# A graph network on one core: VectorE builds the next group's one-hot before the reciprocal and the shift of the norm

## The chip, the cores and the metric

The program runs on one core of one Trainium2 chip. Its engines are TensorE (PE; its weight loads are a row of their own, PEld), VectorE (DVE), ScalarE (ACT), GpSimd (POOL) and SyncE (SP), which here only issues transfers. The metric is the device time of one execution in microseconds (us), lower is better.

## The reference

50,000 nodes with 128 features each pass through four residual layers, each of them `x = x + layer(relu(layernorm(x)))`, over one list of 25,000 edges sorted by target:

```python
h = relu(layernorm(x)); x = x + L0(h)   # messages summed by target, then a GRU cell
h = relu(layernorm(x)); x = x + L1(h)   # relu((h + agg + virtual_node + mean) @ W)
h = relu(layernorm(x)); x = x + L2(h)   # graph attention with four heads
h = relu(layernorm(x)); x = x + L3(h)   # two mean aggregations (SAGE)

def layernorm(x, eps=1e-5):
    m = mean(x, -1); v = var(x, -1)
    return (x - m) / sqrt(v + eps)
```

The change concerns the end of layers L1 and L2. In both, the sums per target must be brought to the rows of all nodes, added to `x`, and the sum normed for the next layer.

## The kernel before

The nodes are padded to 98 groups (`GROUPS`, in the code `Q`) of four tiles of 128 rows; one group is a buffer of 128x512 numbers (256 KB). Edge stages (`edge_sums`, `gat_rows`, `gat_weights`, `gat_sums`) leave sums per target, one column each, in the wide buffer `sums`. Node stages then walk over the 98 groups. The two that norm their result are `gin_nodes` (layer L1, tiles named `gin_...`) and the call `spread_nodes(..., "gn", K["x2"], K["x3"], norm=K["h3"])` (layer L2, tiles named `gn_...`). Two more calls of `spread_nodes`, "s1" and "s2", have no norm.

Within a node stage, for group q:

- GpSimd copies the window of the sums that the group needs (`win`, four copies of 128x128, L1092 and L1661), double buffered.
- TensorE turns the window (`pW`, L1214, L1763). ScalarE copies that from PSUM (`zr`, L1160, L1720).
- VectorE's `places` compares the group's places with the row number and so makes a one-hot matrix `hot` of 128x512 (L1102, L1671). It waits for a transfer of places and for TensorE's `spread` of group q-2, which read the same buffer.
- TensorE's `spread` multiplies `zr` by `hot` (`pB`, L1225, L1775), which puts every sum at its node's row. In gin_nodes it is led by a bias product (L1221).
- VectorE's `result` adds that to x (L1678; in gin_nodes two instructions, L1109 and L1112), and `stats` takes mean and variance (four L1118 or L1684, then four L1124 or L1690, `bn` and `mv`).
- ScalarE takes the root (`sd`, L1167, L1727). VectorE's `scale` makes the reciprocal `rs` (L1132, L1698) and the shift `nm` (L1134, L1700). It waits for `sd`, and for ScalarE to have read the `rs` and `nm` of two groups before.
- ScalarE makes the normed rows (`hn`, tile names gin_hn and gn_h, four instructions, L1175, L1735). In gin_nodes TensorE turns these (`pC`, L1235), ScalarE copies them (`hT`), and TensorE multiplies them by `w_ad` (`pD`, L1244). In "gn" they are stored; their three buffers wait for the store of three groups before.

Each engine runs its own instructions in the order written, and the engines meet through semaphores. What an engine does in its iteration q is written in a loop of its own. VectorE's iteration q handles `scale(q-2)`, `places(q+1)`, `result(q-1)`, `stats(q-1)`. ScalarE's handles `zr(q)`, then `hn(q-2)`, in gin_nodes `hT(q-3)` and the copy of `pD(q-4)`, then `sd(q-1)`. TensorE's in "gn" is turn(q), spread(q-1); in gin_nodes it is pW(q+1), pC(q-3), bias and spread(q), pD(q-4). SyncE loads groups and places ahead (12 buffers in "gn", 11 in gin_nodes) and stores results; before it loads a new block of places, one in four groups, it waits for the `hot` that used the old one last.

Of the kernel before, what the change touches and what calls it, by code (L numbers as in the profile page):

```python
# [52 lines left out]
def stepper(eng, sem, count):  # L53


    def step(ins):
        count[0] += 1
        ins.then_inc(sem, 1)
        eng.wait_ge(sem, count[0])
    return step  # L60
# [7 lines left out]
def tile(t, j):  # L68
    return t[:, j * D:(j + 1) * D]


def places_in(stage, n):

    return 16 * (stage * (13 if n % 2 == 0 else 12) + n // 2 + 1)
# [8 lines left out]
def split_bf16(v, step, out, values, mask, width, c):  # L83

    rest, part_b, part_f = c["rest"], c["part_b"], c["part_f"]
    n_rows = values.shape[0]
    r, b, f, o = (c[k][0:n_rows, 0:width] for k in ("rest", "part_b", "part_f", "chosen"))
    step(v.tensor_copy(r, values))
    for n in range(SPLIT):
        step(v.tensor_copy(b, r))  # L90
        step(v.tensor_copy(f, b))
        if n == 0:
            step(v.tensor_scalar(o, f, mask[:, 0:1], None, ALU.mult))
        else:
            step(v.scalar_tensor_tensor(o, f, mask[:, n:n + 1], o, ALU.mult, ALU.add))
        step(v.tensor_tensor(r, r, f, ALU.subtract))
    step(v.tensor_copy(out, o))
# [922 lines left out]
def gin_nodes(nc, A, K):  # L1020

    S = K["sem"]
    with ExitStack() as st:
# [15 lines left out]
        Q, N0 = GROUPS, GROUPS  # L1039
# [55 lines left out]
        @block.vector  # L1095
        def _(v):
            def places(q):
                n, m = divmod(q, 4)
                v.wait_ge(sl[n % 2], places_in(1, n))
                if q >= 2:  # L1100
                    v.wait_ge(S["node_spread"], N0 + q - 1)
                v.tensor_scalar(pl[:, q % 2, :], lr[:, n % 2, m * W:(m + 1) * W], K["row_no"][:, 0:1], None, ALU.is_equal  # L1102
                                ).then_inc(S["node_hot"], 1)

            def result(q):
                t, o = q1[:, q % QN, :], x[:, q % IN, :]
                v.wait_ge(S["node_spread"], N0 + q + 1)
                v.wait_ge(sq[q % 4], 16 * (q // 4 + 1))
                v.tensor_tensor(t, t, pB[q % 2][:], ALU.add).then_inc(S["gin_sum"], 1)  # L1109
                v.wait_ge(S["gin_sum"], q + 1)  # L1110
                v.wait_ge(sx[(N0 + q) % 4], 16 * ((N0 + q) // 4 + 1))
                v.scalar_tensor_tensor(o, t, 0.0, o, ALU.max, ALU.add).then_inc(S["node_xo"], 1)  # L1112

            def stats(q):
                b = q % 2
                v.wait_ge(S["node_xo"], N0 + q + 1)
                for j in range(GROUP):
                    ins = v.bn_stats(bs[:, b, j, :], tile(x[:, q % IN, :], j))  # L1118
                ins.then_inc(S["node_bn"], 1)
                v.wait_ge(S["node_bn"], N0 + q + 1)  # L1120
                if q >= 2:
                    v.wait_ge(S["node_nm"], q - 1)
                for j in range(GROUP):
                    ins = v.bn_aggr(mv[:, b, j, :], bs[:, b, j, :])  # L1124
                ins.then_inc(S["node_mv"], 1)

            def scale(q):
                b = q % 2
                v.wait_ge(S["node_sd"], q + 1)
                if q >= 2:  # L1130
                    v.wait_ge(S["gin_hn"], q - 1)
                v.reciprocal(rs[:, b, :], sd[:, b, :]).then_inc(S["node_rs"], 1)  # L1132
                v.wait_ge(S["node_rs"], q + 1)
                v.scalar_tensor_tensor(nm[:, b, :], mv[:, b, :, 0], -1.0, rs[:, b, :], ALU.mult, ALU.mult).then_inc(S["node_nm"], 1)  # L1134

            step = stepper(v, S["gin_vector"], [0])
            v.tensor_copy(v3[:], K["v_col"][:].to_broadcast([P, SPLIT])).then_inc(S["gin_v3"], 1)
            places(0)
            v.wait_ge(S["gin_vw"], 1)
            step(v.tensor_copy(vw[:], pV[:]))  # L1140
            split_bf16(v, step, vw_wide[:, 0:D], vw[:], K["mask3"][:], D, scratch)
            step(v.tensor_copy(vw_wide[:, D:2 * D], vw_wide[:, 0:D]))
            v.tensor_copy(vw_wide[:, 2 * D:W], vw_wide[:, 0:2 * D]).then_inc(S["gin_bias"], 1)
            for q in range(Q + 2):
                if 0 <= q - 2 < Q:
                    scale(q - 2)
                if q + 1 < Q:
                    places(q + 1)
                if 0 <= q - 1 < Q:
                    result(q - 1)  # L1150
                    stats(q - 1)
# [436 lines left out]
def spread_nodes(nc, A, K, tag, added, out, w=None, relu=False, norm=None):  # L1588
# [3 lines left out]
    with ExitStack() as st:  # L1592
# [15 lines left out]
        Q, stage = GROUPS, K["node_passes"]  # L1608
# [55 lines left out]
        @block.vector  # L1664
        def _(v):
            def places(q):
                m, r = divmod(q, 4)
                v.wait_ge(l_s[m % 2], places_in(stage, m))
                if q >= 2:
                    v.wait_ge(spread_s, N0 + q - 1)  # L1670
                v.tensor_scalar(pl[:, q % 2, :], lr[:, m % 2, r * W:(r + 1) * W], K["row_no"][:, 0:1], None, ALU.is_equal  # L1671
                                ).then_inc(hot_s, 1)

            def result(q):
                v.wait_ge(spread_s, N0 + q + 1)
                v.wait_ge(x_s[(N0 + q) % 4], 16 * ((N0 + q) // 4 + 1))
                t = x[:, q % IN, :]
                v.tensor_tensor(t, t, pB[q % 2][:], ALU.add).then_inc(yo_s if relu else xo_s, 1)  # L1678

            def stats(q):  # L1680
                b = q % 2
                v.wait_ge(xo_s, N0 + q + 1)
                for j in range(GROUP):
                    ins = v.bn_stats(bs[:, b, j, :], tile(x[:, q % IN, :], j))  # L1684
                ins.then_inc(bn_s, 1)
                v.wait_ge(bn_s, N0 + q + 1)
                if q >= 2:
                    v.wait_ge(nm_s, L0 + q - 1)
                for j in range(GROUP):
                    ins = v.bn_aggr(mv[:, b, j, :], bs[:, b, j, :])  # L1690
                ins.then_inc(mv_s, 1)

            def scale(q):
                b = q % 2
                v.wait_ge(sd_s, L0 + q + 1)
                if q >= 2:
                    v.wait_ge(h_s, L0 + q - 1)
                v.reciprocal(rs[:, b, :], sd[:, b, :]).then_inc(rs_s, 1)  # L1698
                v.wait_ge(rs_s, L0 + q + 1)
                v.scalar_tensor_tensor(nm[:, b, :], mv[:, b, :, 0], -1.0, rs[:, b, :], ALU.mult, ALU.mult).then_inc(nm_s, 1)  # L1700

            places(0)
            for q in range(Q + 2):
                if norm is not None and 0 <= q - 2 < Q:
                    scale(q - 2)
                if q + 1 < Q:
                    places(q + 1)
                if 0 <= q - 1 < Q:
                    result(q - 1)
                    if norm is not None:  # L1710
                        stats(q - 1)
# [217 lines left out]
```

## Time and profile before

| what | value |
|---|---|
| median of 3 runs | 3771.51 us (3768.07 to 3783.43) |
| the profiled execution | 3761.23 us, of it the span from first to last instruction 3759.4 us |
| PE busy | 2835.5 us (75%) |
| PEld busy | 2227.6 us (59%) |
| DVE busy | 2289.9 us (61%) |
| ACT busy | 1927.4 us (51%) |
| POOL busy | 2373.0 us (63%) |
| moved by DMA | 646.76 MB, mean 172 GB/s |

The shares are means over stages with different limits. The normed stage of L1 runs from about 1415 to 1822 us, that of L2 from about 2549 to 2857 us. In the rows further down, an instruction's row gives its start, its duration, engine, line, the operation, what it writes and reads, and how often; merged neighbours of one line are one row, whose duration goes from the first start to the last end. What stands in brackets is the engine's idle time ahead and what ended it.

### The profile page before, as it was taken

The page shows a single profiled execution, that of the slowest core. Times are in us where ns is not written, and L with a number is a line of the kernel's source. Part 1 is how long each engine was busy: PE and PEld are TensorE (multiplying, and loading weights), DVE is VectorE, ACT ScalarE, POOL GpSimd, SP SyncE. Part 2 cuts the span into 40 slices and gives each one's busy share as a digit, 9 for nine tenths or more (in the row PEclk, how much of TensorE's full clock was granted, in tenths as well). Part 3 has the DMA queues.
Part 4 walks back from the last instruction along what each step waited for, and adds up shares of the span by engine and source line. Part 5 has one row for each costly group of instructions (what it writes and reads, how often), then busy time and mean ns, then how long its engine had stood idle before and what let it go on. Part 6 is the DMA issues. An engine that isn't in the chain of part 4 may idle for free. (4 is left out here: it accounts for less than half of the span.)

```text
span 3759.4 us, 68816 instructions
## 1 busy us (share of the span) xinstructions
PE 2835.5 (75%) x17690; PEld 2227.6 (59%) x17690; DVE 2289.9 (61%) x8230; ACT 1927.4 (51%) x4321; POOL 2373.0 (63%) x3592
## 2 busy tenths in 40 slices
PE   6887999999985778999544444265556779989999
PEld 4664555555545767888433333164445778977799
DVE  7775666666654447888311111787886665656655
ACT  9993656666654556777322222026774234633233
POOL 6766999999986772222477776143335775567755
PEclk9998999999997999999655555569998999999999
DMA  2213444444426776666111111007776788999999
GB/s 70 62 51 99 139 136 139 136 140 136 139 97 202 252 239 231 220 218 218 44 26 26 26 26 23 4 1 244 277 274 234 251 253 281 326 317 359 339 308 316
DMA packets 414679, 646.76 MB, mean 172 GB/s; under 512 B 77941, under 2 KB 132034, under 8 KB 414290
## 3 DMA queue, kind: packets, MB, share of 16 engines
q1 hardware_dynamic: 376658, 577.66, 45.5%
q0 software_dynamic: 37632, 64.70, 6.8%
q8 instruction: 148, 2.42, 0.3%
q14 instruction: 241, 1.97, 0.2%
HBM read 358.62 MB, written 257.80 MB: 164 GB/s over the span
## 5 line engine op out<-in xcount | busy, mean ns | idle before, releaser
L838 POOL DMA_INDIRECT e_rows<-h,src_row x392 | 399.9, 1020 | 119.3 <-issue 116.9
L639 ACT ACTIVATE gru_h<-gru_x,gru_nm,gru_rs 128x128 f32<-128x128 f32 x392 | 161.7, 483 | 284.6 <-DVE gru_nm L589 284.6
L1661 POOL COPY s_win<-sums 128x128 f32 x784 | 198.0, 296 | 173.1 <-PE s_pW L1765 151.6
L1299 DVE BATCH_NORM_STATS2 gat_bn<-gat_rows_in 128x6 f32<-128x128 f32 x196 | 42.7, 280 | 414.2 <-DMA gat_rows_in<-x,src_row 414.2
L916 ACT ACTIVATE e_side_T<-e_pT 128x512 f32<-128x512 f32 x196 | 106.8, 594 | 360.0 <-PE e_pT L965 356.2
L871 DVE TENSOR_TENSOR sums<-sums,e_pS 128x128 f32 x588 | 169.8, 289 | 194.8 <-PE e_pS L957 113.4
L1092 POOL COPY gin_win<-sums 128x128 f32 x392 | 99.8, 297 | 290.6 <-PE gin_pW L1214 280.5
L1367 PE MATMUL gat_pT<-ident,gat_h 128*128 128x128 f32 x196 | 54.6, 434 | 298.1 <-ACT gat_h L1334 298.1
L957 PE MATMUL e_pS<-e_hot,e_rows 128*128 128x128 f32 x1176 | 174.4, 294 | 137.4 <-DMA e_rows<-h,src_row 109.2
L1285 POOL DMA_INDIRECT gat_rows_in<-x,src_row x196 | 195.2, 996 | 88.9 <-issue 59.4
L957 PEld LDWEIGHTS e_pS<-e_hot,e_rows 128*128 128x128 f32 x1176 | 150.8, 201 | 160.5 <-DMA e_rows<-h,src_row 126.2
L172 POOL DMA_INDIRECT e_rows<-in_x,src_row x196 | 199.7, 1019 | 71.9 <-issue 58.8
L838 POOL DMA_INDIRECT e_rows<-g,src_row x196 | 196.0, 1000 | 59.7 <-issue 57.9
L1288 POOL DMA_INDIRECT ad_edge<-ad,dst_row x196 | 195.2, 996 | 59.7 <-issue 59.7
L1661 POOL COPY gn_win<-sums 128x128 f32 x392 | 98.6, 295 | 200.8 <-PE gn_pW L1763 192.5
L1775 PE MATMUL gn_pB<-gn_zr,gn_hot 128*128 128x128 f32 x784 | 116.1, 292 | 141.2 <-ACT gn_zr L1720 140.0
L1720 ACT ACTIVATE s_zr<-s_pW 128x512 f32<-128x512 f32 x196 | 117.1, 598 | 204.3 <-PE s_pW L1765 204.3
L1367 PEld LDWEIGHTS gat_pT<-ident,gat_h 128*128 128x128 f32 x196 | 35.0, 216 | 307.6 <-ACT gat_h L1334 307.6
L518 POOL TENSOR_SCALAR gru_hn<-gru_x,gru_rs,gru_nm 128x128 f32<-128x128 f32 x392 | 196.1, 515 | 30.0 <-DVE gru_nm L589 30.0
L1775 PE MATMUL s_pB<-s_zr,s_hot 128*128 128x128 f32 x1568 | 208.5, 276 | 0.0
L1326 ACT ACTIVATE gat_sd<-gat_mv,eps 128x4 f32<-128x4 f32 x49 | 14.6, 298 | 353.0 <-DVE gat_mv L1303 353.0
L1775 PEld LDWEIGHTS gn_pB<-gn_zr,gn_hot 128*128 128x128 f32 x784 | 97.3, 195 | 164.4 <-ACT gn_zr L1720 164.4
(324 smaller groups left out, 9235.2 us busy)
## 6 DMA issues: line engine op xcount, KB each, us to landing
e_side_rows<-h SPq DMA_DIRECT2D x196, 256.0 KB, 4.3
gru_x<-in_x SPq DMA_DIRECT2D x98, 256.0 KB, 2.8
gru_win<-sums SPq DMA_DIRECT2D x392, 64.0 KB, 1.9
x<-gru_x SPq DMA_DIRECT2D x98, 256.0 KB, 2.2
h<-gru_h SPq DMA_DIRECT2D x98, 256.0 KB, 2.0
q<-e_side_out SPq DMA_DIRECT2D x98, 256.0 KB
gin_x<-x SPq DMA_DIRECT2D x98, 256.0 KB, 4.4
gin_q<-q SPq DMA_DIRECT2D x98, 256.0 KB, 4.7
```

The lines of the kernel that those rows point to most:

```text
L172: pool.indirect_dma_start(g[:, k * GROUP + j, :], None, A["x"], bass.IndirectOffsetOnAxis(K["src_row"][:, i:i + 1], 0), bounds_check=NODES ...
L518: ins = pool.tensor_scalar(tile(hn[:, q % 2, :], j), tile(x[:, q % IN, :], j), rs[:, c % 2, 0, j:j + 1], nm[:, c % 2, 0, j:j + 1], ALU.mul ...
L639: ins = act.activation(tile(h1[:, o, :], j), tile(x[:, q % IN, :], j), ACT.Relu, bias=nm[:, c % 2, 1, j:j + 1], scale=rs[:, c % 2, 1, j:j ...
L838: pool.indirect_dma_start(g[:, k * GROUP + j, :], None, table, bass.IndirectOffsetOnAxis(K["src_row"][:, i:i + 1], 0), bounds_check=NODES_ ...
L871: v.tensor_tensor(z, z, tile(pS[s % 2], j), ALU.add).then_inc(S["added"], 1)
L916: act.activation(sT[:, q % 2, :], pT[q % 2][:], ACT.Identity).then_inc(sT_s, 1)
L957: ins = pe.matmul(tile(pS[b], j), g[:, k * GROUP + j, :], tile(oh[:, b, :], j), start=True, stop=True)
L1285: pool.indirect_dma_start(g[:, k * GROUP + j, :], None, K["x2"], bass.IndirectOffsetOnAxis(K["src_row"][:, i:i + 1], 0), bounds_check=NODE ...
L1288: pool.indirect_dma_start(K["ad_edge"][:, i, :], None, K["ad"], bass.IndirectOffsetOnAxis(K["dst_row"][:, i:i + 1], 0), bounds_check=NODES ...
L1661: ins = pool.tensor_copy(tile(win[:, q % 2, :], j), Z[:, bass.ds(at[j], P)])
L1720: act.activation(zr[:, b, :], pW[b][:], ACT.Identity).then_inc(zr_s, 1)
L1775: ins = pe.matmul(tile(pB[b], j), tile(pl[:, b, :], j), tile(zr[:, b, :], j), start=True, stop=True)
```

## The change

In VectorE's loop of both normed stages the call of `places(q + 1)` moves from behind `scale(q - 2)` to ahead of it. In the stages without a norm nothing moves, as `scale` is not called there.

```diff
             for q in range(Q + 2):
+                if q + 1 < Q:
+                    places(q + 1)
                 if 0 <= q - 2 < Q:
                     scale(q - 2)
-                if q + 1 < Q:
-                    places(q + 1)
                 if 0 <= q - 1 < Q:
                     result(q - 1)
                     stats(q - 1)
...
             places(0)
             for q in range(Q + 2):
+                if q + 1 < Q:
+                    places(q + 1)
                 if norm is not None and 0 <= q - 2 < Q:
                     scale(q - 2)
-                if q + 1 < Q:
-                    places(q + 1)
                 if 0 <= q - 1 < Q:
                     result(q - 1)
```

On VectorE in gin_nodes the order of instructions differs as follows, here at the end of one group's statistics and the start of the next iteration; the brackets name the semaphores that an instruction waits for (`node_spread` comes from TensorE's spread, `place_in` from the transfer of places, `node_sd` from ScalarE's root).

```order
 L1124 BN_AGGR gin_mv<-gin_bn 128x2 [waits node_bn]
 L1124 BN_AGGR gin_mv<-gin_bn 128x2 x3
+L1102 TENSOR_SCALAR gin_hot<-gin_place,row_no 128x512 [waits node_spread,place_in0]
 L1132 RECIPROCAL gin_rs<-gin_sd 128x4 [waits node_sd]
 L1134 SCALAR_TENSOR_TENSOR gin_nm<-gin_mv,gin_rs 128x4 [waits node_rs]
-L1102 TENSOR_SCALAR gin_hot<-gin_place,row_no 128x512 [waits node_spread,place_in0]
 L1109 TENSOR_TENSOR gin_q<-gin_q,gin_pB 128x512 [waits pair_in1,node_spread]
 L1112 SCALAR_TENSOR_TENSOR gin_x<-gin_q,gin_x 128x512 [waits node_x_in3,gin_sum]
```

The one-hot now stands between the last aggregate and the reciprocal; nothing else moved.

On VectorE in "gn", from a group in the middle of the stage, before:

```order
L1690 BN_AGGR gn_mv<-gn_bn 128x2 x3
L1698 RECIPROCAL gn_rs<-gn_sd 128x4 [waits node_h,node_sd]
L1700 SCALAR_TENSOR_TENSOR gn_nm<-gn_mv,gn_rs 128x4 [waits node_rs]
L1671 TENSOR_SCALAR gn_hot<-gn_place,row_no 128x512 [waits node_spread,place_in1]
L1678 TENSOR_TENSOR gn_x<-gn_x,gn_pB 128x512 [waits node_x_in2,node_spread]
```

and after:

```order
L1690 BN_AGGR gn_mv<-gn_bn 128x2 x3
L1671 TENSOR_SCALAR gn_hot<-gn_place,row_no 128x512 [waits node_spread,place_in1]
L1698 RECIPROCAL gn_rs<-gn_sd 128x4 [waits node_h,node_sd]
L1700 SCALAR_TENSOR_TENSOR gn_nm<-gn_mv,gn_rs 128x4 [waits node_rs]
L1678 TENSOR_TENSOR gn_x<-gn_x,gn_pB 128x512 [waits node_x_in2,node_spread]
```

The same instruction passes the same two. The orders of TensorE, ScalarE, GpSimd and SyncE are the same before and after.

## Rows read from the trace of the kernel before

**Rows 1.** Busy time by stretch: gin_nodes, "gn", last stage "s2"; columns in text

```profile
1439.00:1803.00 364.00, 340.62 (x2672) 297.81 (x2670) 317.33 (x1203) 274.63 (x738) 92.22 (x364) 1.00 0.66 214
2569.00:2843.00 274.00, 142.29 (x1071) 120.91 (x1069) 231.99 (x1075) 214.32 (x537) 89.28 (x356) 1.00 0.78 277
3650.00:3750.00 100.00, 100.00 (x898) 100.00 (x897) 60.81 (x112) 33.41 (x57) 56.44 (x225) 1.00 0.94 322
```

**Rows 2.** Waits of the whole span: us in total, times, longest

```profile
DVE gin_rs L1132 <- ACT gin_sd L1167: 36.8, 98, 1.4
...
DVE gn_rs L1698 <- ACT gn_sd L1727: 35.7, 98, 0.4
...
PE gin_pB L1225 <- ACT gin_zr L1160: 26.1, 93, 1.2
...
ACT gn_h L1735 <- DMA h<-gn_h: 9.8, 27, 0.6
```

**Rows 3.** Timeline of one group in gin_nodes, DVE, POOL and PE

```profile
1603.98 1.14 PE L1214 MATMUL gin_pW<-w,gin_win 128*128 128x128 f32 x8
...
1604.90 0.38 DVE L1124 BATCH_NORM_AGGREGATE gin_mv<-gin_bn 128x2 f32<-128x6 f32 x4
...
1605.27 1.00 POOL L1092 COPY gin_win<-sums 128x128 f32 x4 [2.91 <-PE gin_pW L1214]
...
1605.48 0.38 PE L1221 MATMUL gin_pB<-gin_vw_wide,one 3*128 3x512 bf16 x1
...
1605.64 0.18 DVE L1132 RECIPROCAL gin_rs<-gin_sd 128x4 f32<-128x4 f32 x1 [0.36 <-ACT gin_sd L1167]
...
1605.97 0.58 DVE L1102 TENSOR_SCALAR gin_hot<-gin_place,row_no 128x512 f32<-128x512 uint8 x1
...
1606.15 1.16 PE L1225 MATMUL gin_pB<-gin_zr,gin_hot 128*128 128x128 f32 x8 [0.28 <-ACT gin_zr L1160]
1606.48 0.67 DVE L1109 TENSOR_TENSOR gin_q<-gin_q,gin_pB 128x512 f32<-128x512 f32 x1
...
1607.14 0.95 PE L1244 MATMUL gin_pD<-w_ad,gin_hT 128*128 128x4 f32 x8
...
1607.95 1.14 PE L1214 MATMUL gin_pW<-w,gin_win 128*128 128x128 f32 x8
...
1608.81 0.38 DVE L1124 BATCH_NORM_AGGREGATE gin_mv<-gin_bn 128x2 f32<-128x6 f32 x4
```

**Rows 4.** Timeline of one group in "gn", DVE, ACT, PE and POOL

```profile
2704.32 0.38 DVE L1690 BATCH_NORM_AGGREGATE gn_mv<-gn_bn 128x2 f32<-128x6 f32 x4
2704.74 0.30 ACT L1727 ACTIVATE gn_sd<-gn_mv,eps 128x4 f32<-128x4 f32 x1 [0.68 <-DVE gn_mv L1690]
...
2705.36 0.49 DVE L1671 TENSOR_SCALAR gn_hot<-gn_place,row_no 128x512 f32<-128x512 uint8 x1
2705.48 1.65 ACT L1735 ACTIVATE gn_h<-gn_x,gn_nm,gn_rs 128x128 f32<-128x128 f32 x4
...
2705.57 1.16 PE L1775 MATMUL gn_pB<-gn_zr,gn_hot 128*128 128x128 f32 x8 [1.47 <-ACT gn_zr L1720]
2705.77 0.68 DVE L1678 TENSOR_TENSOR gn_x<-gn_x,gn_pB 128x512 f32<-128x512 f32 x1
...
2707.33 1.00 POOL L1661 COPY gn_win<-sums 128x128 f32 x4 [2.06 <-PE gn_pW L1763]
2707.39 0.38 DVE L1690 BATCH_NORM_AGGREGATE gn_mv<-gn_bn 128x2 f32<-128x6 f32 x4
```

**Rows 5.** Timeline of VectorE at the end of "gn", after the last one-hot

```profile
2851.06 0.38 DVE L1690 BATCH_NORM_AGGREGATE gn_mv<-gn_bn 128x2 f32<-128x6 f32 x4
...
2853.72 0.38 DVE L1690 BATCH_NORM_AGGREGATE gn_mv<-gn_bn 128x2 f32<-128x6 f32 x4
```

**Rows 6.** The one-hots by line: ns min/median/max, first and last start us

```profile
L1102 DVE TENSOR_SCALAR gin_hot<-gin_place,row_no x98: 468/580/593, 1418.9 to 1803.1; 128x512 f32<-128x512 uint8 x98
...
L1671 DVE TENSOR_SCALAR gn_hot<-gn_place,row_no x98: 473/486/598, 2552.4 to 2846.4; 128x512 f32<-128x512 uint8 x98
```

In rows 1 the columns are the stretch, its length, the busy time of PE, PEld, DVE, ACT and POOL each with its number of instructions, TensorE's granted clock as a share of full speed, the busy share of the DMA engines, and GB/s.

## The prediction

> **What bounds the kernel now.** The chain of work that ended last follows only the last stage, so the two changed stages have to be read by themselves. I read first the busy time by stretch, then the waits, then a timeline of one group of each stage.
>
> The stretches [rows 1] give the pace. In gin_nodes VectorE runs 13 instructions a group, 1203 of them in 364 us are 92.5 groups, so 3.93 us a group. TensorE is busy 94% of that, VectorE 87%. In "gn" it is 12 instructions a group: 1075 are 89.6 groups in 274 us, 3.06 us a group. There VectorE leads with 85%, ScalarE has 78%, TensorE 52%, and the transfers 78% at 277 GB/s.
>
> The waits [rows 2] say what the rest of VectorE's time is: 98 times in each stage the reciprocal waits for ScalarE's root, 36.8 us and 35.7 us in all, 0.36 us each. TensorE in gin_nodes waits 26.1 us for the copied window `zr`, 0.28 us each.
>
> The timelines show that VectorE closes the loop. Call M the end of the aggregates. In "gn" [rows 4] M is 2704.70, the root starts at 2704.74, the one-hot at 2705.36 (M+0.66), the add at 2705.77, the next aggregates end at 2707.77: 3.07 us later. The 0.66 us are 0.37 of waiting and 0.29 of reciprocal and shift. From the add to the next M there is work without a gap, 2.00 us. ScalarE waits 0.68 us for the aggregates before its root, so it follows VectorE. In gin_nodes [rows 3] M is 1605.28, the next 1609.19: 3.91 us. The same wait stands there; the reciprocal starts at 1605.64, the one-hot 0.33 later, the bias add 0.51 after that, and the next M 2.71 after the start of that add.
>
> **The change.** 98 one-hots in each stage move ahead of the wait for the root. No instruction is added or removed, no transfer changes place on its queue, and the other engines keep their order. Behind the one-hot there now queue the reciprocal and the shift, for which ScalarE's `hn` waits, but not its `zr`, which stands ahead of `hn`.
>
> *Does the one-hot start at once?* It waits for TensorE's spread of the group before the one just normed next. In "gn" that spread starts at 2705.57 and ends 1.16 later, at 2706.73, the next M is 2707.77 [rows 4]: it is 1.04 us early. In gin_nodes it ends at 1607.31, M is 1609.19, 1.88 us early [rows 3]. If the group shortens to 2.8 us in "gn", about 0.8 us are left. So the wait costs nothing.
>
> *How much of it is hidden?* The root comes back 0.37 us after M. A one-hot holds up the next instruction by 0.41 us where GpSimd is silent (2705.36 to 2705.77 [rows 4]), and by 0.51 us where it overlaps GpSimd's window copies (1605.97 to 1606.48, while the copies run from 1605.27 to 1606.27 [rows 3]). So this is nearly a swap of 0.37 of waiting for 0.41 to 0.51 of work, and the wait disappears.
>
> *Does "gn" keep its short one-hot?* No, I think. In "gn" the copies run from 2707.33 to 2708.33 and M is 2707.77: today the one-hot comes after them, at its old place M+0.66 [rows 4]. TensorE's and GpSimd's instants hang on the root (start at M), so after the change the copies still start about 2.63 us after the former M, which is now just ahead of the next M, and the one-hot lies on top of them. I take the price of gin_nodes, 0.58 instead of 0.49 us. No one-hot of all 196 took longer than 598 ns [rows 6], which bounds it.
>
> The Trainium skill ("SBUF — State Buffer", Who interferes with whom) has it that VectorE in a two-port mode and GpSimd hold the shared port pair for a whole instruction, and that the second to come fully blocks. The trace agrees that the two disturb each other, with 0.58 against 0.49 us, but the loss there is 0.09 us and not a whole copy.
>
> *"gn", the sum.* An instruction on VectorE starts before its neighbour's end, as the add behind the 0.49 us one-hot starts after 0.41 [rows 4]; I let the one-hot start 0.05 before M. The reciprocal follows 0.50 later, at M+0.45, when the root is long back; then 0.33 for reciprocal and shift beside GpSimd's copies (the distance of gin_nodes [rows 3]; 0.29 without them), and 2.00 from add to M. This is 2.78 us. Lower bound: the one-hot costs nothing at all; this can be seen at the end of the stage, where there is none and M follows M at 2.66 us (2851.06 to 2853.72 [rows 5]). Upper bound without a new mechanism: the one-hot starts 0.03 after M and holds 0.51, 2.87.
>
> *What comes late next in "gn".* `hn` starts at M+0.78 today (2705.48). The shift will be ready at about M+0.9, so `hn` starts near M+0.95, ends at M+2.60 and the next root is wanted at M+2.82. That leaves about 0.2 us of ScalarE's present 0.68. Against it stand the waits of `hn` for a stored buffer, 27 in the stage, 9.8 us in all, 0.36 each [rows 2], which the 0.68 swallow now. One of four groups has one, because SyncE stops for the old places there. With 0.2 to swallow them, 0.15 of 0.36 gets through, 0.04 a group. So 2.82 us. The transfers would need 277 x 3.06 / 2.82 = 301 GB/s; the last stage moves 322 [rows 1], so they can.
>
> Gain in "gn": (3.06 - 2.82) x 95 groups at full pace = 23 us.
>
> *gin_nodes, the sum.* VectorE alone would take 0.45 + 0.33 + 2.71 = 3.49 us. But TensorE's row has hardly any air [rows 3]: 1.50 from the window product (1603.98) to the bias (1605.48), 0.38 for that, 0.99 from the spread (1606.15) to `pD`, 0.81 from there to the next window product: 3.68, and only 0.28 waiting. TensorE becomes the bound. If the spread starts 0.07 before the bias's end, as neighbours on VectorE do, the sum is 3.61, the bound below; 3.70 is the one above. I take 3.66, from the mean of 3.93 less the waits of 0.28. Copying `zr` starts when the window product (1.14) is over, and takes with its hand-over about the time that TensorE needs for `pC` and the bias, so that chain doesn't ask for more. GpSimd idles 2.91 us a group and doesn't matter.
>
> Gain in gin_nodes: (3.93 - 3.66) x 95 = 26 us.
>
> The sum is 49 us. Nothing outside these stages changes. Of the profiled execution's 3761.2 us this leaves 3712. The median of the runs shown is 10.3 above it, so I expect 3722.
>
> **The rivals.**
>
> *Both gain more.* If in "gn" the one-hot vanishes entirely (2.66) and TensorE comes down to 3.61: 38 + 30 = 68 us, 3703. For it speaks that 0.41 less 0.05 is just 0.36; against it that the copies will lie under the one-hot. 8%.
>
> *Stored buffers take "gn" back.* Closer groups mean fuller transfer queues; if a store of `h` lands 0.8 us later than now, the fourth group's wait grows from 0.36 to about 1.2, of which 1.0 gets through, 0.25 a group: 2.78 + 0.25 = 3.03, a gain of 3 in "gn". With 26 in gin_nodes 29 us, 3742. For it: 78% of the DMA time is taken already and the share rises to 85%. Against it: the last stage runs at 94% [rows 1]. 10%.
>
> *The port.* GpSimd's window is four copies in 1.00 us, 0.25 each. If the one-hot had to sit out one whole copy rather than 0.10, "gn" would come to 2.82 + 0.15 = 2.97 and gain 9: 35 us in all, 3737. Against it stand the one-hots of gin_nodes, whose median of 580 ns and maximum of 593 [rows 6] show that most meet the copies and none pays a whole one. 6%. The rule of the exclusive pair (the Trainium skill, "SBUF — State Buffer", Who interferes with whom) would make it so; by it the sum would be this rival's.
>
> *gin_nodes gains nothing*, as its TensorE already fills 94% and each small stall adds: 23 us from "gn" alone, 3748. Against it: its 0.28 us of waiting are measured behind `zr`, which follows the root and thus M. 6%.
>
> *No change that can be measured*: the wait only moves, for instance if the root were late by as much as the one-hot took. Nothing in the rows does this; 3%.
>
> *Slower.* The one-hot now stands at the head and waits for TensorE's spread; if that comes late, the reciprocal, the shift, `hn` and the next root stand behind it, where before they ran ahead. The cost per group is what the spread is late after M, less the 0.36 gained. The deciding point is a spread 0.36 us after M, 1.4 us later than today in "gn" and 2.2 in gin_nodes; at 0.6 after M in "gn" it would lose 0.24 x 95 = 23 us, and with gin_nodes waiting in the same way 46: 3817. For it speaks only that TensorE becomes the bound in gin_nodes; but there VectorE, being faster, merely arrives earlier and waits in its idle time. 3%.
>
> **How the numbers follow.** The forecast has 64%; the predicted time is its value, 3722. The range goes from the case of more gain (3703, rounded to 3702) to that in which stored buffers eat "gn" (3742) with a few us for the offset between profile and median, 3745. It leaves out the last three rivals, 12%, and a share of the others. A measurement of this kernel tells about 0.5%, 19 us, from no change. Every case down to a gain of 23 is faster by that: 94%, of which I give 5 away for what I have not thought of. Faster 0.89, same 0.07, slower 0.04.
>
> **What would show it.** In the profile after: VectorE's waits for the root gone in both stages (36.8 and 35.7 us to nearly nothing); the one-hot of "gn" at 580 instead of 486 ns; groups of 2.8 and 3.66 us; TensorE near 100% in gin_nodes and its wait for `zr` gone; VectorE in gin_nodes waiting instead for the spread, ahead of the one-hot; ScalarE's waits for stored buffers in "gn" more than 9.8 us. The prediction is wrong if "gn" keeps 3.0 us a group, with VectorE waiting for a late root, or if gin_nodes is bound by something else than TensorE.

## The result and the profile after

The changed kernel takes 3710.91 us (median of 4 runs, 3702.96 to 3721.0), the kernel before 3770.27 us (4 runs, 3768.07 to 3783.43). The ratio is 0.9845, 95% interval 0.983 to 0.986. The profiled execution after took 3706.74 us, its span 3704.9 us: 54.5 less than the one before.

Busy time by stretch in the middle of gin_nodes and of "gn", with the columns of [rows 1]:

```profile
1440.00:1770.00 330.00, 329.39 (x2634) 293.61 (x2633) 304.41 (x1190) 268.51 (x728) 131.56 (x364) 1.00 0.74 235
2545.00:2785.00 240.00, 140.77 (x1048) 119.98 (x1049) 227.30 (x1047) 210.62 (x525) 111.15 (x352) 0.99 0.89 312
```

TensorE in gin_nodes is at 99.8% where it had 94% [rows 1]. In "gn" VectorE comes to 95% from 85%, and the transfers to 89% at 312 GB/s from 78% at 277.

The waits of the whole span (us in total, times, longest), which answer to [rows 2]:

```profile
ACT gin_ad L1190 <- PE gin_pD L1244: 62.8, 91, 2.0
...
ACT gn_h L1735 <- DMA h<-gn_h: 9.4, 18, 1.3
...
DVE gn_rs L1698 <- ACT gn_sd L1727: 4.6, 8, 1.0
...
DVE gin_rs L1132 <- ACT gin_sd L1167: 2.8, 9, 0.6
...
PE gin_pB L1225 <- ACT gin_zr L1160: 1.2, 2, 0.6
```

VectorE's waits for the root are gone from this list but for 2.8 and 4.6 us where it had 36.8 and 35.7, and TensorE's wait for `zr` fell from 26.1 to 1.2 us. (Pauses under 0.15 us do not count as waits in this view.) A new one is ScalarE's in gin_nodes, 62.8 us for the product `pD`; before it was 4.5. The waits for stored rows are fewer (18 instead of 27) but longer (at most 1.3 us instead of 0.6).

One group of gin_nodes after, which answers to [rows 3]:

```profile
1602.75 0.38 DVE L1124 BATCH_NORM_AGGREGATE gin_mv<-gin_bn 128x2 f32<-128x6 f32 x4
...
1603.05 0.45 DVE L1102 TENSOR_SCALAR gin_hot<-gin_place,row_no 128x512 f32<-128x512 uint8 x1
1603.07 1.14 PE L1214 MATMUL gin_pW<-w,gin_win 128*128 128x128 f32 x8
1603.24 0.17 ACT L1190 COPY gin_ad<-gin_pD 128x16 f32<-128x16 f32 x1 [0.69 <-PE gin_pD L1244]
1603.31 0.30 ACT L1167 ACTIVATE gin_sd<-gin_mv,eps 128x4 f32<-128x4 f32 x1
...
1603.65 0.18 DVE L1132 RECIPROCAL gin_rs<-gin_sd 128x4 f32<-128x4 f32 x1
...
1604.36 1.47 POOL L1092 COPY gin_win<-sums 128x128 f32 x4 [2.16 <-PE gin_pW L1214]
...
1604.57 0.39 PE L1221 MATMUL gin_pB<-gin_vw_wide,one 3*128 3x512 bf16 x1
1604.66 0.78 DVE L1112 SCALAR_TENSOR_TENSOR gin_x<-gin_q,gin_x 128x512 f32<-128x512 f32 x1
...
1604.89 1.16 PE L1225 MATMUL gin_pB<-gin_zr,gin_hot 128*128 128x128 f32 x8
...
1605.88 0.95 PE L1244 MATMUL gin_pD<-w_ad,gin_hT 128*128 128x4 f32 x8
1606.38 0.38 DVE L1124 BATCH_NORM_AGGREGATE gin_mv<-gin_bn 128x2 f32<-128x6 f32 x4
...
1606.70 1.14 PE L1214 MATMUL gin_pW<-w,gin_win 128*128 128x128 f32 x8
```

The aggregates end at 1603.13, the one-hot starts at 1603.05, before they have ended. The next aggregates start 3.63 us after these. TensorE goes round in the same 3.63 (1603.07 to 1606.70) with no idle time in brackets: 1.50 to the bias, 0.32 to the spread, 0.99 to `pD`, 0.82 to the next window. ScalarE stands behind `pD` with the copy `ad`, so the root starts 0.18 after the aggregates end instead of 0.03, and the reciprocal starts 0.60 after the one-hot did. Between the two VectorE is idle for 0.15 us (1603.50 to 1603.65), in nearly every group and just too short for the list of waits. So of the 0.36 us that it waited per group in gin_nodes, 0.15 are left; in "gn" nothing is left in the quick groups.

"gn" shows three kinds of group. Here are two of them in a row, a quick one and one with a stall, answering to [rows 4]:

```profile
2589.94 0.38 DVE L1690 BATCH_NORM_AGGREGATE gn_mv<-gn_bn 128x2 f32<-128x6 f32 x4
...
2592.19 1.65 ACT L1735 ACTIVATE gn_h<-gn_x,gn_nm,gn_rs 128x128 f32<-128x128 f32 x4 [1.06 <-DMA h<-gn_h]
2592.63 0.38 DVE L1690 BATCH_NORM_AGGREGATE gn_mv<-gn_bn 128x2 f32<-128x6 f32 x4
2592.93 0.45 DVE L1671 TENSOR_SCALAR gn_hot<-gn_place,row_no 128x512 f32<-128x512 uint8 x1
2592.94 1.30 POOL L1661 COPY gn_win<-sums 128x128 f32 x4 [1.38 <-PE gn_pW L1763]
2593.75 0.28 ACT L1727 ACTIVATE gn_sd<-gn_mv,eps 128x4 f32<-128x4 f32 x1
...
2594.06 0.18 DVE L1698 RECIPROCAL gn_rs<-gn_sd 128x4 f32<-128x4 f32 x1 [0.68 <-ACT gn_sd L1727]
```

From 2589.94 to 2592.63 it is 2.69 us. In the second group `hn` has to wait 1.06 us for a stored buffer, the root behind it is late, and VectorE's reciprocal waits 0.68. The third kind, where GpSimd's copies start ahead of the one-hot:

```profile
2656.65 0.38 DVE L1690 BATCH_NORM_AGGREGATE gn_mv<-gn_bn 128x2 f32<-128x6 f32 x4
2656.91 1.20 POOL L1661 COPY gn_win<-sums 128x128 f32 x4 [1.58 <-PE gn_pW L1763]
2656.94 0.55 DVE L1671 TENSOR_SCALAR gn_hot<-gn_place,row_no 128x512 f32<-128x512 uint8 x1
```

The one-hot takes 0.55 there instead of 0.45; from group to group it is 0.55 and 0.50 by turns, and such groups take 2.78 and 2.73 us. The one-hots of both stages, which answer to [rows 6]:

```profile
L1102 DVE TENSOR_SCALAR gin_hot<-gin_place,row_no x98: 452/454/557, 1420.8 to 1773.5; 128x512 f32<-128x512 uint8 x98
...
L1671 DVE TENSOR_SCALAR gn_hot<-gn_place,row_no x98: 452/454/560, 2525.8 to 2788.9; 128x512 f32<-128x512 uint8 x98
```

Their median is 454 ns in both stages, where it was 580 and 486. From the first to the last of 98 shifts, gin_nodes takes 1434.5 to 1784.8 us, 3.61 a group (before 1432.5 to 1814.7, 3.94), and "gn" 2531.7 to 2797.6, 2.74 a group (before 2558.3 to 2854.7, 3.06). The two gain 32 and 31 us in the profiles. All the rest of the program was 8 us longer in this pair of profiles, without a change to it: 2 us ahead of gin_nodes, 3 between the two stages and 3 behind "gn".

### The profile page after: what moved, and what is told of

Read it like the earlier page. It is cut to its first block and busy times, and to the rows that moved or that the text cites. A ratio compares the mean times of both kernels' runs of the same rounds, so it can differ in the third digit from the quotient of the medians.

```text
span 3704.9 us, 68816 instructions
## 1 busy us (share of the span) xinstructions
PE 2833.9 (76%) x17690; PEld 2231.1 (60%) x17690; DVE 2281.5 (62%) x8230; ACT 1925.4 (52%) x4321; POOL 2441.0 (66%) x3592
## 5 line engine op out<-in xcount | busy, mean ns | idle before, releaser
L1092 POOL COPY gin_win<-sums 128x128 f32 x392 | 139.5, 399 | 224.3 <-PE gin_pW L1214 212.5
L1661 POOL COPY gn_win<-sums 128x128 f32 x392 | 123.0, 356 | 148.3 <-PE gn_pW L1763 140.0
L1775 PEld LDWEIGHTS s_pB<-s_zr,s_hot 128*128 128x128 f32 x1568 | 192.0, 193 | 0.2 <-issue 0.2
```

Source lines behind the costliest of these rows:

```text
L1092: ins = pool.tensor_copy(tile(win[:, q % 2, :], j), Z[:, bass.ds(at[j], P)])
L1661: ins = pool.tensor_copy(tile(win[:, q % 2, :], j), Z[:, bass.ds(at[j], P)])
L1775: ins = pe.matmul(tile(pB[b], j), tile(pl[:, b, :], j), tile(zr[:, b, :], j), start=True, stop=True)
```

## The experiments

**1 and 2. One stage at a time.** Each takes one of the diff's two moves and leaves the other stage as before.

```diff
 # gin_nodes in the first kernel, spread_nodes in the second
+                if q + 1 < Q:
+                    places(q + 1)
...
                     scale(q - 2)
-                if q + 1 < Q:
-                    places(q + 1)
```

> Theory (the filled gap): each stage gains by itself, from its own wait for the root. gin_nodes goes from 3.94 to 3.61 us a group, as in the changed kernel (98 shifts from 1434.5 to 1784.8 us), and "gn" keeps 3.06: 31 us faster than before, ratio 0.992. Rival (the stages are coupled, for instance through transfers or the clock that the shorter first stage leaves behind): the gain differs from 31 us by over 8, or "gn" changes its 3.06 us a group.

Measured: 3734.78 us against 3765.03, ratio 0.9922 (0.9906 to 0.9939). The shifts of both stages (ns min/median/max, first and last start):

```profile
L1134 DVE SCALAR_TENSOR_TENSOR gin_nm<-gin_mv,gin_rs x98: 161/162/280, 1436.7 to 1788.7; 128x4 f32<-128x4 f32 x98
...
L1700 DVE SCALAR_TENSOR_TENSOR gn_nm<-gn_mv,gn_rs x98: 161/161/290, 2538.1 to 2834.3; 128x4 f32<-128x4 f32 x98
```

These are 3.63 and 3.05 us a group: the first stage has all of its gain but 0.02, the second is as before.

> Theory (the filled gap): gin_nodes keeps 3.94 us a group, "gn" goes from 3.06 to about 2.74 (98 shifts in the changed kernel from 2531.7 to 2797.6 us), about 30 us faster than before, ratio 0.992; the gains of this run and of the one with the change in gin_nodes alone add up to that of the whole change, 58 us. Rival (coupled stages): they do not add up within 10 us.

Measured: 3729.32 us, ratio 0.9913 (0.9896 to 0.9929). The same two rows of that kernel:

```profile
L1134 DVE SCALAR_TENSOR_TENSOR gin_nm<-gin_mv,gin_rs x98: 161/217/315, 1434.5 to 1815.3; 128x4 f32<-128x4 f32 x98
...
L1700 DVE SCALAR_TENSOR_TENSOR gn_nm<-gn_mv,gn_rs x98: 161/195/280, 2562.1 to 2825.4; 128x4 f32<-128x4 f32 x98
```

These are 3.93 and 2.71. The two gains are 0.78% and 0.87%, together 1.65%, 62 us; by the medians they are 30 and 36 us, together 66. The whole change has 1.55%, 59 us. Each stage takes per group what it takes in the kernel before or after, to within 0.03 us, so neither disturbs the other.

**3. The one-hot earlier, but not in the wait.** It now stands between the statistics and the aggregates of the group before.

```diff
 # stats(q) of both stages
                     ins = v.bn_stats(bs[:, b, j, :], tile(x[:, q % IN, :], j))
...
+                if q + 3 < Q:
+                    places(q + 3)
...
 # the loop, only places(1) and places(2) are left there
-                if q + 1 < Q:
+                if q < 2:
                     places(q + 1)
```

> Both stages make the one-hot still earlier, between the statistics and the aggregates of the group before, ahead of the wait but not in it. Theory (the filled gap): the reciprocal again waits about 0.37 us behind the aggregates in every group, so the stages keep 3.0 to 3.1 and 3.9 to 4.0 us a group: ratio to before 0.998 to 1.003. Rival (what gains is that the one-hot, and with it TensorE's spread, is ready earlier): as fast as the changed kernel or faster, ratio 0.984.

Measured: 3729.53 us, ratio 0.9908 (0.9891 to 0.9924). Neither theory had that: it gains 35 us, more than half of the change. Its waits for the root:

```profile
DVE gn_rs L1702 <- ACT gn_sd L1731: 38.7, 98, 1.0
DVE gin_rs L1134 <- ACT gin_sd L1169: 35.7, 98, 0.4
```

They are all there, 98 times in each stage, as the theory of the filled gap said. What it lacked is a second gap. VectorE in "gn" in this kernel:

```profile
2653.39 0.18 DVE L1702 RECIPROCAL gn_rs<-gn_sd 128x4 f32<-128x4 f32 x1 [0.36 <-ACT gn_sd L1731]
...
2653.68 0.69 DVE L1680 TENSOR_TENSOR gn_x<-gn_x,gn_pB 128x512 f32<-128x512 f32 x1
...
2654.40 0.87 DVE L1686 BATCH_NORM_STATS2 gn_bn<-gn_x 128x6 f32<-128x128 f32 x4
...
2655.19 0.47 DVE L1673 TENSOR_SCALAR gn_hot<-gn_place,row_no 128x512 f32<-128x512 uint8 x1
...
2655.58 0.37 DVE L1694 BATCH_NORM_AGGREGATE gn_mv<-gn_bn 128x2 f32<-128x6 f32 x4
```

The one-hot starts 0.79 us after the statistics, and the aggregates 0.39 after it. Where the aggregates follow directly, they start 0.89 to 0.91 after the statistics whose results they read (0.91 in the kernel before, 0.89 in experiment 10 below); in the code they wait for a semaphore that VectorE's own statistics raise. So about 0.12 of the one-hot's 0.41 fell into a pause between two dependent neighbours that had been there anyway. In gin_nodes it moreover stands clear of GpSimd's copies (median 470 instead of 580 ns), which is worth about as much again, and the stage gains 0.24 a group. The groups are at 3.70 and 2.95 us. Readiness of the one-hot is not what gains: in this kernel it is ready earliest, and the kernel is slower than the changed one.

**4 and 5. Less work for TensorE in gin_nodes, before and after the change.** Three of four products `pD` are left out, and the fourth is over 16 columns of another matrix.

```diff
-                for j in range(GROUP):
-                    ins = pe.matmul(pD[:, b, j * HEADS:(j + 1) * HEADS], tile(hT[:, b, :], j), K["w_ad"][:], start=True, stop=True)
+                ins = pe.matmul(pD[:, b, :], tile(hT[:, b, :], 0), K["w1"][:, 0:GROUP * HEADS], start=True, stop=True)
```

> The kernel before, with three of the four products of gin_pD left out and the fourth over 16 columns (its output is not used rightly after that): TensorE has about 0.7 us less to do in each group of gin_nodes. Theory: VectorE's chain of aggregates, root, reciprocal bounds this stage before the change, so it keeps 3.94 us a group, at most 0.03 less. Rival (TensorE, 94% busy, already sets the pace with its small stalls): it falls by 0.2 us a group or more, some 20 us.

Measured: 3756.52 us, ratio 0.9974 (0.9954 to 0.9995), 3.79 us a group (98 shifts from 1433.5 to 1800.7). Of about 0.7 us less work TensorE returned 0.5 as waiting:

```profile
PE gin_pB L1225 <- ACT gin_zr L1160: 73.5, 95, 1.2
...
DVE gin_rs L1132 <- ACT gin_sd L1167: 35.7, 98, 0.4
```

The root's wait is unchanged. The 0.15 that the group did lose lie in VectorE's own work: the one-hot is at its short form, and so is the shift (161 ns, before 199).

```profile
L1102 DVE TENSOR_SCALAR gin_hot<-gin_place,row_no x98: 468/486/579, 1419.8 to 1790.2; 128x512 f32<-128x512 uint8 x98
```

The shorter TensorE lets GpSimd's copies start earlier, and the one-hot is clear of them. So the expectation of at most 0.03 missed by the price of that overlap. VectorE's loop through the root was still the bound; less work for TensorE made it quicker only by way of GpSimd.

> The changed kernel with the same three of four products left out. Theory: after the change TensorE is the bound of gin_nodes, so the stage falls from 3.61 us a group to what VectorE's own work takes, 3.40 to 3.50 us a group, 11 to 20 us less than the changed kernel. Rival (ScalarE's wait for gin_pD, 62.8 us in 91 times, or VectorE already bounds): no change for VectorE as bound, 3.6 us a group; or, if the late root through ScalarE is the cause, VectorE waits for the root again.

Measured: 3690.8 us (2 runs), ratio 0.9811 (0.9779 to 0.9843). The shifts of gin_nodes:

```profile
L1134 DVE SCALAR_TENSOR_TENSOR gin_nm<-gin_mv,gin_rs x98: 161/202/281, 1431.0 to 1766.5; 128x4 f32<-128x4 f32 x98
```

This is 3.46 us a group, 0.15 less than in the changed kernel. That is as much as experiment 4 gained over the kernel before, so the times alone do not tell whether TensorE's work sets the pace; what VectorE and TensorE wait for does:

```profile
PE gin_pB L1225 <- ACT gin_zr L1160: 42.4, 96, 0.8
```

TensorE, which had waited 1.2 us in the whole stage with the change in, waits in every group again. VectorE's idle 0.15 us ahead of the reciprocal is gone: in a group of this kernel the one-hot starts at 1603.46 and the reciprocal at 1603.91, 0.45 later instead of 0.60. In experiment 4, by contrast, VectorE's 0.36 us of waiting stayed as they were. So with the change in, TensorE's work did set the pace; without it, it did not. The further differences in VectorE's own work nearly cancel: the second add is 0.08 shorter and the shift holds up its neighbour 0.08 longer.

**6. GpSimd silent in "gn".**

```diff
                 for j in range(GROUP):
-                    ins = pool.tensor_copy(tile(win[:, q % 2, :], j), Z[:, bass.ds(at[j], P)])
+                    cols = P if tag != "gn" or q < 2 else 1
+                    ins = pool.tensor_copy(win[:, q % 2, j * D:j * D + cols], Z[:, bass.ds(at[j], cols)])
```

> The changed kernel, with GpSimd's window copies in "gn" cut from 128 columns to 1 from the third group on (the sums that are added are then wrong): GpSimd is all but silent there. Theory (the port): every one-hot takes 0.45 us, every shift 0.16, and "gn" runs at 2.66 to 2.69 us a group without the stretches of 2.74 to 2.78; only the four stalls of 0.7 to 1.0 us behind stored buffers stay, mean 2.70 against 2.74. Rival (the alternation of 2.74 and 2.78 is not from GpSimd): they stay, mean 2.74.

Measured: 3699.05 us (2 runs), ratio 0.9833 (0.9804 to 0.9861), 2.70 us a group (2529.6 to 2791.9). The one-hots of "gn":

```profile
L1672 DVE TENSOR_SCALAR gn_hot<-gn_place,row_no x98: 451/454/490, 2523.8 to 2783.3; 128x512 f32<-128x512 uint8 x98
```

None is above 490 ns, and no stretch of 2.73 and 2.78 is left: nearly every group takes 2.70. The shift did not shorten, it has a median of 203 ns, and of the four stalls only two stayed, of 0.4 and 0.3 us; these parts of the expectation missed. The alternation is GpSimd's.

**7, 8 and 9. Five buffers for the normed rows of "gn".** Experiment 8 is the changed kernel again, 9 the kernel of 7 timed beside it.

```diff
-            hn = c.sb(n("h"), [P, 3, W])
+            hn = c.sb(n("h"), [P, 5, W])
...
 # store_h: one store on a semaphore at a time
+                if q >= 3:
+                    sp.wait_ge(hout_s[(L0 + q) % 3], 16 * ((L0 + q) // 3))
...
 # normed
-                if q >= 3:
-                    act.wait_ge(hout_s[(L0 + q) % 3], 16 * ((L0 + q) // 3))
+                if q >= 5:
+                    act.wait_ge(hout_s[(L0 + q - 5) % 3], 16 * ((L0 + q - 5) // 3 + 1))
```

> The changed kernel with five buffers for the normed rows of "gn" instead of three. Theory (stored buffers make the stalls): ScalarE's waits for stored rows (9.4 us in 18) are gone, and so are the four groups of 3.4 to 3.7 us; "gn" comes to 2.69 to 2.72 us a group on the mean, 2 to 5 us less. Rival (transfers are too slow at 312 GB/s, and the wait only moves to SyncE and from there to VectorE's loads): the stalls stay, elsewhere.

Measured: 3695.64 us (2 runs), ratio 0.9824 (0.9795 to 0.9852). ScalarE has no wait for a store left, past the stage's start no group is above 2.78 us, and the mean is 2.69 (2530.0 to 2791.3).

> The changed kernel once more, for the variance of its stalls behind stored buffers: 3.61 us a group in gin_nodes; "gn" at 2.69 in most groups, with stretches of 2.74 to 2.78 and a handful of stalls, mean 2.71 to 2.85 (2.71 to 2.85 is what the four kernels with this order in "gn" and three buffers have shown). Ratio to before 0.984.

Measured: 3714.11 us (3701.03 to 3723.72), ratio 0.9841 (0.9811 to 0.9871). Its profile has nine stalls, of 0.9 to 2.4 us, and 2.89 us a group in "gn", above the 2.85 that I had set as the limit:

```profile
ACT gn_h L1735 <- DMA h<-gn_h: 23.7, 21, 2.7
...
DVE gn_rs L1698 <- ACT gn_sd L1727: 17.0, 13, 2.3
```

> The kernel with five buffers for the normed rows of "gn" again, now timed beside the changed kernel. Theory (the stalls come from the store of the normed rows): no wait of ScalarE for a store, no group above 2.8 us, mean 2.69 to 2.70; 2 to 10 us faster than the changed kernel on the same chip. Rival: noise, the two within 1 us.

Measured: 3698.97 us (3696.24 to 3702.28), ratio 0.9812 (0.9786 to 0.9838), 2.69 a group. The medians differ by 15 us, more than I had expected, and the runs lie within 6 us instead of 23. So the stalls behind three buffers cost the changed kernel 0.05 us a group in one profile and 0.20 in another. Of the 17 us by which the spans of these two profiles differ (3704.9 and 3721.9), 15 lie in "gn". That they also make the scatter of the runs without a profile is likely and not shown.

**10. Reciprocal and shift behind the add, too** (in "gn", with five buffers).

```diff
                 if q + 1 < Q:
                     places(q + 1)
-                if norm is not None and 0 <= q - 2 < Q:
-                    scale(q - 2)
                 if 0 <= q - 1 < Q:
                     result(q - 1)
-                    if norm is not None:
-                        stats(q - 1)
+                if norm is not None and 0 <= q - 2 < Q:
+                    scale(q - 2)
+                if norm is not None and 0 <= q - 1 < Q:
+                    stats(q - 1)
```

> As the five-buffer kernel, and in "gn" the reciprocal and the shift move behind the add as well: one-hot, add, reciprocal, shift, statistics. They then fill the pause between the add and the statistics that read its result. Theory (VectorE pays about 0.12 us wherever an instruction reads what the one ahead of it wrote, and any independent work there hides it): VectorE's work adds up to 2.51 us a group; the transfers would need 340 GB/s for that, more than the 322 of the last stage, so 2.51 to 2.62 us a group, 7 to 17 us less than with five buffers alone. Rival (after the change the root's round trip through ScalarE still sets the pace, or ScalarE does): 2.69 or more a group, no gain.

Measured: 3688.2 us (3684.39 to 3691.94), ratio 0.9783 (0.9756 to 0.9809), 10.8 us less than with five buffers alone. This is the fastest kernel here. One group of its "gn":

```profile
2651.46 0.38 DVE L1692 BATCH_NORM_AGGREGATE gn_mv<-gn_bn 128x2 f32<-128x6 f32 x4
...
2651.76 0.48 DVE L1673 TENSOR_SCALAR gn_hot<-gn_place,row_no 128x512 f32<-128x512 uint8 x1
2652.15 0.68 DVE L1680 TENSOR_TENSOR gn_x<-gn_x,gn_pB 128x512 f32<-128x512 f32 x1
...
2652.75 0.17 DVE L1700 RECIPROCAL gn_rs<-gn_sd 128x4 f32<-128x4 f32 x1
...
2653.18 0.86 DVE L1686 BATCH_NORM_STATS2 gn_bn<-gn_x 128x6 f32<-128x128 f32 x4
2653.29 1.65 ACT L1737 ACTIVATE gn_h<-gn_x,gn_nm,gn_rs 128x128 f32<-128x128 f32 x4 [0.29 <-DVE gn_nm L1702]
...
2654.07 0.38 DVE L1692 BATCH_NORM_AGGREGATE gn_mv<-gn_bn 128x2 f32<-128x6 f32 x4
```

From aggregates to aggregates it is 2.61, on the mean 2.58 us (98 shifts, 2534.0 to 2784.7). Reciprocal and shift fill the pause between the add and the statistics: the reciprocal starts 0.60 after the add, where the statistics started 0.71 after it. ScalarE waits for the shift now, VectorE for nobody: it is busy 97%, and the transfers 95% at 332 GB/s.

**11. The same with the one-hot among the statistics.** To experiment 10 it adds the diff of experiment 3, for "gn" alone.

> As the kernel with the shift behind the add, but the one-hot stands between the statistics and the aggregates of "gn", where it gained 0.13 us a group by itself: add, reciprocal, shift, statistics, one-hot, aggregates. Theory: VectorE's work adds up to about 2.37 us a group; ScalarE has 2.39 and the transfers are then the bound: 2.45 to 2.62 us a group, not more than with the shift behind the add. Rival (the order does not matter any more, as transfers are the bound in both): the same time within 2 us.

Measured: 3719.25 us, ratio 0.9869 (0.9843 to 0.9896): 31 us slower than experiment 10, and 2.90 us a group. Neither theory had that. What it shows is a wait that no other kernel here has:

```profile
DVE gn_hot L1673 <- PE gn_pB L1779: 49.7, 96, 1.9
```

The one-hot was put half a group ahead of where TensorE's spread frees its buffer. Then spread, one-hot, aggregates, root, `zr` and the next spread stand in one ring: 0.11 us from spread to one-hot, 0.40 to the aggregates, 0.41 to the root, 0.20 to `zr`, 0.63 to the spread and 1.16 for it, 2.91 in all. This is the mechanism that the prediction named as its slower rival: a late spread holds up the one-hot and, behind it, the root.

## Why the prediction was right

It gave 3722 us, range 3702 to 3745; measured were 3710.91. The gain was 59 us where 49 were forecast. In the profiles the two stages gained 62 us, 13 more than forecast. The rest of the program, which was to stay as it is, took 8 of them back, and the median lies 4 us above the profiled execution where 10 were taken, which gave 6 more. That the time came out well inside the range owes something to luck: without the 8 us it would have been about 3703, at its edge.

*VectorE's wait for the root closes the loop in both stages*: shown. The waits vanished with the change, in gin_nodes down to 0.15 us a group, and the stages gained separately (experiments 1 and 2); a one-hot outside the wait left it whole (3); taking work from TensorE before the change left it whole (4). Of the 98 one-hots a stage, 95 changed places; the first three stand ahead of any shift in both kernels. It changes nothing in the sum, which goes by 95 groups.

*The one-hot starts at once*: right. Past the start of the stages it waited for nothing; experiment 11 shows what it would have cost.

*The overlap with its neighbour*: 0.08 us where I took 0.05.

*The one-hot of "gn" takes 0.58 us under GpSimd's copies*: this step failed in most groups. Its median is 454 ns; only where the copies start first is it 0.49 to 0.56. When the one-hot starts first, as at 2592.93 against 2592.94, it keeps 0.45 and the copies stretch to 1.30. The copies do start 2.62 us after the former M, as I had said (2.63), but the next M came at 2.69 and not at 2.78, so the one-hot starts together with them and often first. Of the 0.09 between the 2.78 of the sum and the 2.69 of most groups, 0.05 is this one-hot and 0.03 the overlap. With the stalls and the stretches of 2.73 and 2.78, the 2.82 us a group became 2.74, 8 us over the stage. In gin_nodes, too, the one-hot moved clear of the copies, which I had not seen, but there TensorE is the bound and it gains nothing.

*TensorE becomes the bound of gin_nodes*: right, 99.8% busy, and the waits of experiments 4 and 5 show that the bound changed hands. Its round is 3.63 where I took 3.66, and the mean over the stage, with its start and its end, is 3.61, 5 us over the stage. What I said would show beside it, VectorE waiting for the spread ahead of the one-hot, did not: ScalarE waits for `pD` instead, the root is that much later, and this is where VectorE's free time went.

*Stored buffers take 0.04 a group*: the mechanism is right and the size was not a constant. ScalarE's waits for them were to rise above 9.8 us; they were 9.4 in the profile after and 23.7 in experiment 8. The two profiles against five buffers put the cost at 0.05 and 0.20. The rival that they eat the gain of "gn" was 10% on my list; in the worse profile they ate about 19 us of its 36. The rival of more gain, 8%, was half true: gin_nodes came down to just its 3.61, and "gn" to halfway between 2.82 and its 2.66.

*The port*: ruled out as a full block of the one-hot, since the longest in both stages of all these kernels is 632 ns. The Trainium skill ("SBUF — State Buffer", Who interferes with whom) has it that the order of issue decides which of the two fully blocks. Here, in "gn" after the change, the order decides whether the one-hot pays: with it first it keeps its 0.45 us and GpSimd's four copies take 1.30 us instead of 1.00; with the copies first it takes up to 0.10 more. But the copies pay then too, 1.20 us, and the 0.30 that they lose at most is less than the whole of the one-hot. The measurement decides: both are held up, and neither by a full instruction of the other.

Both stages' terms were off in the same direction, so the range had need of its reach on the fast side.

## What to carry to other kernels

A wait that the same engine takes every round, for a short trip to another engine and back, is worth as much independent work as fits in it; read its length beside the duration of a candidate, and check that what the candidate itself waits for is ready by then. Then look at who is next: here TensorE in one stage, a store's buffers in the other. Moved half a group too far ahead, the same instruction closed a ring and lost two thirds of what the stage had gained.

## What the runs showed of the hardware

VectorE loses about 0.12 us between an instruction and the next one if that waits, by a semaphore, for its result: 0.89 to 0.91 us from four statistics to the aggregates, 0.79 to an independent instruction. Whether the dependence or the wait for the semaphore costs this, no experiment separates. Independent work in such a place is partly free. In experiment 3 that is worth about 0.12 us in each group of both stages, some 23 of its 35 us, an estimate (the rest is the one-hot clear of the copies); in experiment 10 it gave 11 us.

GpSimd's copies and VectorE disturb each other, and who pays depends on how they lie. In "gn" after the change the copies pay in either order (1.30 or 1.20 us instead of 1.00), and the one-hot only behind them; in gin_nodes before it, where the one-hot met the last of the copies, it alone paid (0.58 us) and the copies kept 1.00 [rows 3]. In gin_nodes after the change the copies lie over the second add, which reads two tensors from SBUF: the copies take 1.47 us instead of 1.00, the add 0.78 instead of 0.69. It costs nothing there, as neither is the bound and VectorE has 0.15 us of idle time in each group.
